# The order of two VectorE subtractions in a linear-attention and routed-expert kernel

## The diff under test

In each step that has another pair to transpose and is not a `g_step`, VectorE's subtraction for the second tile of pair s + 1 moves from behind `qkv_rest(s)` to in front of it. In the `g_step`s the order stays. The streams of the other engines, the buffers and the semaphores stay as they are.

```diff
                 if m >= 0:
                     add(m, 1)
+                if s + 1 < NPAIR and not g_step:
+                    rest(s + 1, 1)
                 if s < NPAIR:
                     qkv_rest(s)
                 if g_step:
                     g_rest(s // PB - 1, s)
-                if s + 1 < NPAIR:
-                    rest(s + 1, 1)
+                    if s + 1 < NPAIR:
+                        rest(s + 1, 1)
                 if s + 3 < NPAIR:
                     x_stats(s + 3, 1)
                     x_moments(s + 3)
```

## What the kernel has to compute

```python
def reference(x, wq, wk, wv, wo, gate_w, experts):      # x: 8 x 4096 x 512
    y = layernorm(x)
    Q, K, V = y @ wq.T, y @ wk.T, y @ wv.T              # D = 64
    energy  = einsum('bnd,bne->bde', K, V)              # per batch, no softmax
    x = x + (Q @ energy * sqrt(3 / D)) @ wo.T
    y = layernorm(x)
    gates = sinkhorn(y @ gate_w, 8 rounds)              # 8 experts
    values, idx = top_k(gates per expert, n / 8 tokens)
    out_e = y[idx] @ experts * hard_value               # 512 x 512 each
    return x + scatter(out_e)
```

## Baseline

| what | value |
|---|---|
| median of 3 runs | 1152.2 us (1150.18 to 1152.33) |
| profiled execution, its own time | 1149.96 us |
| its span in the profile | 1148.2 us |
| busy share of the span | TensorE 84%, VectorE 85%, ScalarE 63%, GpSimd 66% |
| the chain that ended last, largest shares | VectorE 45%, TensorE 25%, issue 12%, GpSimd 11%, ScalarE 4% |
| 300 to 400 us (attention): busy of 100 us | TensorE 98.54, VectorE 98.95, ScalarE 77.66, GpSimd 86.77 |
| VectorE's waits between 100 and 560 us | 8.3 us in all, 17 waits |

### Profiler output for the unedited kernel

The page is one execution under the profiler, slowest core; times in us unless marked ns, Lnnn a source line. Parts: engine busy times, 40 slices in busy tenths (PEclk is TensorE's granted clock), DMA queues, the critical chain, the costliest instruction groups (busy, mean ns, idle before and its releaser), DMA issues.

```text
span 1148.2 us, 26217 instructions
## 1 busy us (share of the span) xinstructions
PE 966.7 (84%) x7780; PEld 706.1 (61%) x7781; DVE 978.8 (85%) x2167; ACT 727.1 (63%) x1832; POOL 757.8 (66%) x1257
## 2 busy tenths in 40 slices
PE   7999999999999999999857742232689999999994
PEld 6988888888888888888623321112545555555552
DVE  5999999999999999999877777788867777777773
ACT  3557777777777777777774355514656565656552
POOL 7876679798787987879659950000056666676664
PEclk9999999999999999999987775566979999999998
DMA  5546767677676777767483100000045555455541
GB/s 183 154 136 232 251 227 251 229 242 255 229 250 229 249 240 238 245 233 245 191 328 130 62 1 0 0 0 0 10 138 169 166 168 165 161 172 169 169 147 41
DMA packets 59323, 192.44 MB, mean 168 GB/s; under 512 B 10462, under 2 KB 10462, under 8 KB 59232
## 3 DMA queue, kind: packets, MB, share of 16 engines
q1 hardware_dynamic: 42912, 143.30, 37.3%
q0 software_dynamic: 16320, 47.98, 12.8%
HBM read 103.43 MB, written 93.32 MB: 171 GB/s over the span
## 4 chain that ended last, share of the span: by engine, by line
DVE 45%; PE 25%; issue 12%; POOL 11%; ACT 4%; POOLq 1%; DMA 1%; SPq 0%; DVEq 0%; ACTq 0%
DVE y_pair L868 10%; DVE stats L858 10%; DVE big L879 10%; DVE qkv L872 4%; POOL big L583 3%; POOL qT L548 2%; POOL qT L539 2%; PE bank L1531 2%; PE q_banks L1554 2%; PE q_banks L1553 2%; PE q_banks L1555 2%; PE bank L1555 2%; PE bank L1554 2%; PE bank L1553 2%; DVE mvx L863 2%
## 5 line engine op out<-in xcount | busy, mean ns | idle before, releaser
L1334 PE MATMUL q_banks<-w_hi,y_pair 128*128 128x200 f16 x1024 | 257.6, 252 | 4.6 <-DVE g_lo L892 4.0
L1335 PE MATMUL q_banks<-w_lo,y_pair 128*128 128x200 f16 x1024 | 257.5, 251 | 0.0
L1336 PE MATMUL q_banks<-w_hi,y_pair 128*128 128x200 f16 x1024 | 257.4, 251 | 0.0
L583 POOL DMA_INDIRECT big<-out_dram,idx_g x104 | 106.6, 1025 | 174.8 <-ACT idx_g L780 141.8
L646 ACT ACTIVATE squares<-big,mvx 128x512 f16<-128x512 f32 x256 | 186.1, 728 | 51.9 <-DVE big L879 51.5
L427 POOL TENSOR_SCALAR y<-big,nm,rs 128x512 f32<-128x512 f32 x256 | 194.7, 768 | 14.0
L639 ACT ACTIVATE y_pair<-bank 128x512 f16<-128x512 f32 x256 | 152.8, 597 | 78.7 <-PE bank L1320 78.7
L868 DVE TENSOR_TENSOR y_pair<-bank,y_pair 128x512 f16<-128x512 f32 x256 | 174.4, 681 | 9.8 <-ACT y_pair L639 9.7
L858 DVE BATCH_NORM_STATS2 stats<-big 128x6 f32<-128x512 f32 x256 | 174.4, 682 | 0.0
L1320 PE MATMUL bank<-ident,y 128*128 128x128 f32 x1024 | 156.5, 276 | 2.2 <-POOL y L427 1.3
L1320 PEld LDWEIGHTS bank<-ident,y 128*128 128x128 f32 x1024 | 122.7, 141 | 55.7 <-POOL y L427 19.9
(11 more groups left out here) (289 smaller groups left out, 2467.3 us busy)
## 6 DMA issues: line engine op xcount, KB each, us to landing
big<-in_L_attn_x_dram SPq DMA_DIRECT2D x128, 512.0 KB, 4.4
out_dram<-big SPq DMA_DIRECT2D x128, 512.0 KB, 2.9
big<-in_L_ffn_experts_dram SPq DMA_DIRECT2D x8, 1024.0 KB, 5.3
big<-out_dram,idx_g POOLq DMA_INDIRECT x104, 3.4
out_dram<-big,idx_s POOLq DMA_INDIRECT x100, 2.8
big<-in_L_attn_wo_dram SPq DMA_DIRECT2D x2, 128.0 KB, 2.7
big<-in_L_attn_wq_dram SPq DMA_DIRECT2D x1, 128.0 KB, 2.6
big<-in_L_attn_wk_dram SPq DMA_DIRECT2D x1, 128.0 KB, 2.8
```

Source lines behind the costliest of these rows:

```text
L583: pool.indirect_dma_start(xg[:, j], None, rows, bass.IndirectOffsetOnAxis(ap=idx_g[:, j:j + 1], axis=0), bounds_check=B * N - 1, oob_is_er ...
L1334: nc.tensor.matmul(o, y_hi[:, k % 4, f], w_hi[:, c, w], start=c == 0, stop=False)
L1335: nc.tensor.matmul(o, y_hi[:, k % 4, f], w_lo[:, c, w], start=False, stop=False)
L1336: ins = nc.tensor.matmul(o, y_lo[:, k % 4, f], w_hi[:, c, w], start=False, stop=c == CH - 1)
```

## Measured

Change in run time: +1.4%.

With the change the kernel takes 1167.7 us (median of 4 runs, 1166.84 to 1169.32) against 1152.26 us for the kernel before in the same comparison: the ratio is 1.0142, with a 95% interval of 1.0127 to 1.0156. It became slower, by 15.4 us between the two medians and by 16.4 us as the ratio has it (the ratio is not the quotient of the two medians, which is 1.0134).

The account below looks back on a forecast made before the run. VectorE was taken to set the pace from step 18: 12 to 13 us of added waits, at most 2 us either way in the first 18 steps, some waits perhaps absorbed, gave 1164 us, between 1157 and 1168; slower by over 0.2%: 89%.

Parts of the forecast that it names:

- The main cause, VectorE waiting in every later step: Steps from 18 on: the rest, put in front, waits for ScalarE's late high part, starting 0.13 us after VectorE came free.
- The wait does not shrink with time: Add, square, high part, rest and next add form a loop, so each later step takes about 4.37 us, not 4.24.
- that term: Steps 18 to 126 without six G steps: 103 steps at 0.12 to 0.13 us each, 12 to 13 us.
- the one on the first 18 steps: First 18 steps: VectorE idles 0.46 us before a rest, so the exchange should cost or gain at most 2 us.
- Waits that the change would absorb: VectorE's few present waits: some of them may be absorbed by the delay; no separate size given.
- TensorE's earlier projection: Rival: it removes VectorE's waits and shortens the first 18 steps, ending near 1147 us; faster by over 0.2% given 5%.

## Review

### Why the prediction was right in its cause and too low in its size

**The main cause, VectorE waiting in every later step, held.** The prediction said that the exchange puts in front a subtraction whose operand is not ready: VectorE would wait for the high part (ScalarE's f16 copy) of the second transposed tile, which stands behind the high part of q, k, v and a square, and the square waits for VectorE's first add. That is what the traces show. In the changed kernel the high part ends at 309.52 us and the subtraction starts at 309.55, 0.14 us after VectorE could have started it by these rows, and a step takes 4.38 us in place of 4.24. With the exchange made from step 18 on alone the kernel took 1165.82 us, 14.6 us above the kernel before (1151.19 us in that comparison). Two runs take the wait away in two ways: with that exchange and one more of VectorE's own instructions, a statistics, in front of the subtraction the kernel took 1148.27 us, and with the whole change and the first square moved behind the second tile's high part on ScalarE, most steps were back at 4.24 us and the kernel took 1156.2 us. In the 13 steps of this last kernel that stayed at 4.38 to 4.43 us the subtraction again started 0.03 us behind the end of the high part, which there had waited for TensorE. So the subtraction in front costs nothing by itself, and that VectorE's subtraction for q, k, v starts later does not lengthen the step either: it started later still in the fastest of these kernels. The wait is the cause.

**The wait does not shrink with time: held.** The add, the square, the two high parts, the subtraction and the next add are one loop, so that the first step that is late makes all later ones late. The chain of waits in the changed kernel runs through just these, and between G steps its steps take 4.38 us one after the other (4.42 us right behind a G step, one of the eight steps in which a batch's matrix is made).

**The size of that term was a little low.** The prediction took 0.12 to 0.13 us for each of 103 steps, 12 to 13 us. The step grew by 0.14 us, and from step 18 to the end of the attention the changed kernel falls back by 13.7 us. The wait itself was as predicted: unrounded, 0.72 us pass from the second add to the subtraction in place of 0.59, which is 0.13. The last 0.01 us follows the subtraction: the next instruction starts 0.608 us behind it, and 0.598 us where it had not waited.

**The step that failed is the one on the first 18 steps.** In these VectorE has no adds yet. The prediction said that VectorE has idle time there, since one of its subtractions waits 0.46 us for ScalarE, and that the exchange should cost or gain at most 2 us. With the exchange made in those steps alone the kernel took 3.0 us more (1154.18 against 1151.19 us). So the term that the prediction put at nothing, give or take 2 us, is 3.0 us. The idle time was no slack. By the chain of waits it was the end of a loop that runs through VectorE itself: its subtractions, statistics and moments, then GpSimd's normalisation, which waits for the moments, then TensorE's transposes, then ScalarE's high part, for which VectorE waited. What delays VectorE's moments in this loop delays all of it. The exchange put a wait of 0.29 us into that loop in every second step, and two steps went from 6.81 to 7.12 us. No run took this wait away, so that the cost of the first steps is measured and their loop is read from the chain.

**Waits that the change would absorb: hardly any.** The prediction let some of VectorE's few waits shrink and named 1164 us, 11.8 us above the kernel before and the low end of its sum. VectorE's waits at the G steps, 0.74 and 0.27 us each, stayed as they were. Only at the end of the attention did one shrink: from step 125 to step 126 it took 3.61 us in place of 4.02, and two waits of VectorE that stood there before, 0.35 us for TensorE and 0.37 us for ScalarE, are gone; the 13.7 us above are what is left after that. With 2.8 us from the first steps they make 16.5 us, and the measured ratio of 1.0142 is 16.4 us.

**TensorE's earlier projection brought nothing.** The prediction named this as the way to a faster kernel, near 1147 us. TensorE does get the subtraction earlier, 2.50 us behind the first add in place of 2.83, but the chain of waits in such a step does not go through TensorE, before or after, and the step became longer.

### What to carry to other kernels

Before an instruction is put ahead on an engine that runs without waits, look up when its operand is ready in the profile of before, to a few hundredths of a microsecond, and ask whether the producer stands behind something that waits for this very engine; if so, a delay that small is paid in every round. An idle time is slack only where the chain that ends it does not come back through the engine itself: follow its releaser back until it does, or does not. A short wait can hide from the list of waits, where an instruction's recorded end lies behind the point at which the next could start; the distance from start to start shows it.

### What was not expected of the hardware

With the exchange from step 18 on and the second tile's statistics moved in front of the subtraction as well, the kernel took 1148.27 us, 2.9 us less than the one before, although VectorE does the same instructions. Its common step takes 4.17 us in place of 4.24. In the rows one distance differs: from the moments to the next add pass 0.15 us (308.58 to 308.73), where the kernel before has 0.22 us (305.48 to 305.70). In the kernel before the moments stand right behind the second tile's statistics, which they read and wait for; in the faster one the subtraction and the rest of q, k, v stand between. That the wait for the instruction just ahead is what costs the 0.07 us was not tried by itself. Nor is VectorE alone on the chain of waits in that kernel: it lies on TensorE for 42% of the span there (25% before), and some four steps in sixteen take 4.24 to 4.47 us, VectorE waiting for a high part that had waited for TensorE's transpose.

A wait of one engine for another's result cost little beyond the result's own time: VectorE's subtraction started 0.03 us after ScalarE's high part was recorded as ended, in the first steps as in the later ones.
